# Second tile's relative scores copied head by head on GpSimd, and a new step order, in a two-layer attention kernel

### What is the reference?

```python
x = x + attention0(layernorm(x), ctx)     # relative positions, clipped at +-16, on keys and on values
x = x + moe_ffn(layernorm(x))             # top-1 of 4 experts, exact gelu, then a layer norm
x = x + attention1(layernorm(x), ctx)     # causal, masked
x = x + bit_linear(layernorm(x))          # ternary weight, 8-bit activations

# in attention0:
logits = einsum('bhqd,bhkd->bhqk', q, k) + einsum('bhqd,qkd->bhqk', q, rel_k)
w = softmax(logits)
o = einsum('bhqk,bhkd->bhqd', w, v) + einsum('bhqk,qkd->bhqd', w, rel_v)
```

### Which lines change?

GpSimd copies the second tile's relative scores out of `rel1`, head by head, so that one head's 256 keys lie next to each other: 12 heads go into the second half of three experts' first FFN weights, 4 heads into the buffer of the late weights. VectorE's sums of scores 8 to 15 read them there. The loads of the second half of the expert weights now wait, besides the first band, until all 16 scores steps of the first attention are done. The list of steps is in a new order, in both attentions.

```diff
+        by_head_w1 = w1_mem[:, 0:(E - 1) * C * I].rearrange("p (j f b k) -> p j f b k", f=2, b=2, k=S)[:, :, 1, :, :]
+        by_head_late = late_mem[:, LATE_FIRST:LATE_FIRST + RG * S].rearrange("p (h k) -> p h k", k=S)
+        W1_HEADS = 2 * C * (E - 1)
+        def rel_by_head(h):
+            return by_head_w1[:, h // 2, h % 2, :] if h < W1_HEADS else by_head_late[:, h - W1_HEADS, :]
...
             pool.dma_start(rows[:, 0, :], rows_in[0:D].partition_broadcast(P)).then_inc(rows_loaded[0], 16)
+            def turned(o, first, last):
+                return rel1[:, o, MARGIN:MARGIN + S, first:last]
+            pool.wait_ge(rel_loaded[1], 16 * RG)
+            Gp.tensor_copy(by_head_w1[:, 0:RG, :, :], turned(0, 0, H8).rearrange("p k (j b) -> p j b k", b=2)).then_inc(rel_turned, 1)
+            Gp.tensor_copy(by_head_w1[:, RG:RG + 2, :, :], turned(1, 0, RG).rearrange("p k (j b) -> p j b k", b=2)).then_inc(rel_turned, 1)
+            Gp.tensor_copy(by_head_late[:, :, :], turned(1, RG, H8).rearrange("p k h -> p h k")).then_inc(rel_turned, 1)
             Gp.tensor_copy(v0[:, :, :, DK:ROWS], step_v.unsqueeze(2).broadcast_to([P, T, H, STEPS])).then_inc(steps_ready, 1)
...
             pool.wait_ge(band_loaded[0], 16)
+            pool.wait_ge(scored, T * PAIRS)
             for e in range(E):
                 load_expert(e, 1)
...
-                            dve.wait_ge(rel_loaded[u], 16 * RG)
+                            if u == 0:
+                                dve.wait_ge(rel_loaded[u], 16 * RG)
+                            else:
+                                dve.wait_ge(rel_turned, 1)
...
+                    if n == PAIRS + RG:
+                        dve.wait_ge(rel_turned, 3)
...
-                        added = rel[u][:, h // H8, MARGIN:MARGIN + S, h % H8] if a < T else mask_add[:, u, 0:nk]
+                        added = mask_add[:, u, 0:nk] if a >= T else rel_by_head(h) if u else rel0[:, h // H8, MARGIN:MARGIN + S, h % H8]
```

The list of steps, cut to the stretch of the first attention and the start of the FFN:

```diff
-    scores 4, probs_T 0
-    scores 5, probs_T 1
-    scores 6
-    scores 7, sums 0, probs_T 2, b1 0, probs_T 3
-    scores 8
-    scores 9, inverse 0
-    scores 10, probs_T 4
-    scores 11, probs_T 5
-    scores 12, weigh 0, sums 1, probs_T 6, probs_T 7, unload 0
-    scores 13, inverse 1, probs_T 8, weigh 1, probs_T 9, probs_T 10, band_T 0, unload 1, sums 2
-    probs_T 11
-    scores 14, inverse 2, rel_v 0
-    scores 15, probs_T 12, out0 0, ffn_stats 0, probs_T 13, sums 3, values1 0, weigh 2, ffn_in 0
-    unload 2, probs_T 14, probs_T 15, router 0, inverse 3, unload 3, weigh 3, experts 0, keys1 0
-    up 0, up 1, band_T 1, up 2, gelu 0, rel_v 1, up 3, out0 1, up 4
+    scores 3, probs_T 0
+    scores 4, probs_T 1
+    scores 5, sums 0
+    scores 6, probs_T 2, probs_T 3
+    scores 7, inverse 0
+    scores 8
+    scores 9, probs_T 4, probs_T 5
+    scores 10
+    scores 11
+    scores 12, weigh 0, unload 0, probs_T 6, probs_T 7
+    scores 13
+    scores 14, weigh 1, band_T 0, sums 1, inverse 1, unload 1, b1 0
+    scores 15, sums 2, probs_T 8, sums 3, probs_T 9, rel_v 0, probs_T 10, probs_T 11, out0 0
+    inverse 2, probs_T 12, weigh 2, ffn_stats 0, probs_T 13, values1 0, ffn_in 0, probs_T 14, probs_T 15
+    unload 2, router 0, inverse 3, weigh 3, experts 0, unload 3, keys1 0, up 0, up 1
+    band_T 1, up 2, rel_v 1, up 3, out0 1, up 4, gelu 0, ffn_stats 1, up 5
```

More of the change, by code:

```diff
@@ L110 @@
     scores 2
-    scores 3
-    scores 4, probs_T 0
-    scores 5, probs_T 1
-    scores 6
-    scores 7, sums 0, probs_T 2, b1 0, probs_T 3
-    scores 8
-    scores 9, inverse 0
-    scores 10, probs_T 4
-    scores 11, probs_T 5
-    scores 12, weigh 0, sums 1, probs_T 6, probs_T 7, unload 0
-    scores 13, inverse 1, probs_T 8, weigh 1, probs_T 9, probs_T 10, band_T 0, unload 1, sums 2
-    probs_T 11
-    scores 14, inverse 2, rel_v 0
-    scores 15, probs_T 12, out0 0, ffn_stats 0, probs_T 13, sums 3, values1 0, weigh 2, ffn_in 0
@@ L131 @@
+    band_T 1, up 2, rel_v 1, up 3, out0 1, up 4, gelu 0, ffn_stats 1, up 5
+    ffn_in 1, up 6, router 1, up 7, experts 1, ffn_out 0, gelu 1, down 0, down 1
+    up 8, up 9, l1_stats 0, up 10, l1_in 0, gelu 2, up 11, gelu 3, up 12
+    l1_q 0, up 13, up 14
+    scores 16, up 15
     scores 17
     scores 18, down 2, down 3, probs_T 16, probs_T 17, ffn_out 1
-    scores 19
-    scores 20, l1_stats 1, probs_T 18
+    scores 19, probs_T 18
+    scores 20, l1_stats 1
     scores 21, probs_T 19
     scores 22, weigh 4, l1_in 1, sums 4
-    scores 23, inverse 4, l1_q 1, probs_T 20, probs_T 21
@@ L138 @@
-    scores 24, probs_T 22, unload 4, probs_T 23, sums 5
-    scores 25
+    scores 23, inverse 4, probs_T 20, l1_q 1, probs_T 21, probs_T 22, unload 4, sums 5
+    scores 24, probs_T 23
+    scores 25, inverse 5
     scores 26
-    scores 27, inverse 5, probs_T 24
-    scores 28, weigh 5, probs_T 25, unload 5, sums 6
+    scores 27, weigh 5, probs_T 24, unload 5
+    scores 28, sums 6, probs_T 25
     scores 29
-    scores 30
-    scores 31, probs_T 26, probs_T 27, out1 0, inverse 6, probs_T 28, probs_T 29, x3_stats 0, sums 7
@@ L146 @@
-    weigh 6, unload 6, quantise 0, probs_T 30, probs_T 31, inverse 7, unload 7, weigh 7, out1 1
-    x3_stats 1, quantise 1, finish 0, bit 0, bit 1, finish 1
+    scores 30, probs_T 26, out1 0, probs_T 27
+    scores 31, inverse 6, x3_stats 0, sums 7, probs_T 28, unload 6, weigh 6, quantise 0, probs_T 29
+    probs_T 30, probs_T 31, inverse 7, weigh 7, unload 7, out1 1, bit 0, x3_stats 1, quantise 1
+    finish 0, bit 1, finish 1
 """
@@ L344, in _program @@
         rel_loaded = [sem(f"rel_loaded{t}") for t in range(T)]
+        rel_turned = sem("rel_turned")
         w_written = [sem(f"w_written{t}") for t in range(T)]
```

### Where does the old version spend its time?

The page is one execution under the profiler, slowest core; times in us unless marked ns, Lnnn a source line. Parts: engine busy times, 40 slices in busy tenths (PEclk is TensorE's granted clock), DMA queues, the critical chain, the costliest instruction groups (busy, mean ns, idle before and its releaser), DMA issues.

```text
span 135.4 us, 2887 instructions; the slowest of 8 cores (132.0 to 135.4 us)
## 1 busy us (share of the span) xinstructions
PE 124.0 (92%) x1014; PEld 108.7 (80%) x1014; DVE 81.1 (60%) x322; ACT 61.3 (45%) x184; POOL 45.9 (34%) x67
## 2 busy tenths in 40 slices
PE   7989998969999999996999999999999979998961
PEld 7778787866768987895999989999998858895640
DVE  5854949999996586601123245305432898779691
ACT  3046277999958454013311010020068494998110
POOL 8579999974206410404004102300000212001620
PEclk9999999999999999999999999999999999999999
DMA  3899467999732999151790000000000000000002
GB/s 111 152 333 299 110 205 120 181 306 306 238 79 60 257 290 352 58 163 38 160 376 9 0 5 0 0 0 5 0 0 0 0 0 0 5 5 0 5 0 77
DMA packets 7370, 14.57 MB, mean 108 GB/s; under 512 B 1628, under 2 KB 3932, under 8 KB 7356
## 3 DMA queue, kind: packets, MB, share of 16 engines
q0 software_dynamic: 1840, 6.95, 17.9%
q1 hardware_dynamic: 4668, 6.20, 17.2%
q10 hardware_dynamic: 848, 1.24, 2.6%
HBM read 11.24 MB, written 2.87 MB: 104 GB/s over the span
## 4 chain that ended last, share of the span: by engine, by line
PE 45%; DMA 23%; ACT 10%; DVE 10%; issue 6%; SPq 3%; ACTq 0%; POOL 0%; DVEq 0%
PE PS L889 26%; ACT w L611 6%; DMA band<-w_scr 5%; PE PS L973 5%; PE PS L1087 5%; DMA w_scr<-rel 4%; DMA w_mem<-in_pack_q 4%; DMA rel<-e_scr 3%; DMA w_scr<-w 3%; ACT rel L611 3%; SPq L425 3%; PE PS L1002 3%; DVE sm L739 2%; DMA e_scr<-band 2%; PE PS L1022 2%
## 5 line engine op out<-in xcount | busy, mean ns | idle before, releaser
L611 ACT ACTIVATE rel<-sm,mx 128x256 f32<-128x256 f32 (+1 forms) x48 | 24.7, 551 | 9.2 <-DVE mx L739 7.0
L452 POOL TENSOR_TENSOR rs<-rs,minus_half 128x1 f32<-128x1 f32 x10 | 6.0, 597 | 58.1 <-DVE rs L667 58.0
L739 DVE CUSTOM_DVE_ANT_0 sm<-PS,rel 128x256 f32<-128x256 f32 x32 | 18.1, 621 | 0.6 <-issue 0.6
L973 PE MATMUL PS<-k,q 128*128 128x256 f32 x64 | 16.0, 382 | 0.3 <-DVE mx L739 0.3
L889 PE MATMUL PS<-w,w_mem 128*128 128x128 f32 x128 | 15.8, 278 | 0.0
L889 PE MATMUL PS<-rel,w_mem 128*128 128x128 f32 x128 | 15.6, 278 | 0.0
L889 PEld LDWEIGHTS PS<-rel,w_mem 128*128 128x128 f32 x128 | 14.9, 192 | 0.3
L889 PEld LDWEIGHTS PS<-w,w_mem 128*128 128x128 f32 x128 | 14.9, 192 | 0.2
L642 ACT ACTIVATE w<-PS 128x512 f32<-128x512 f32 x4 | 2.4, 597 | 27.3 <-PE PS L889 27.3
L1002 PE MATMUL PS<-const_mem,rel 128*128 128x128 f32 x80 | 12.4, 280 | 1.4 <-ACT rel L611 1.3
L739 DVE CUSTOM_DVE_ANT_0 sm<-PS,mask_add 128x256 f32<-128x256 f32 (+1 forms) x32 | 9.8, 353 | 5.5 <-issue 4.9
(11 more groups left out here) (168 smaller groups left out, 218.9 us busy)
## 6 DMA issues: line engine op xcount, KB each, us to landing
w_mem<-in_w POOLq DMA_DIRECT2D x8, 512.0 KB, 7.9
wf_mem<-in_wf POOLq DMA_DIRECT2D x1, 1024.0 KB, 9.0
rel<-e_scr SPq DMA_DIRECT2D x6, 158.0 KB, 3.4
e_scr<-band ACTq DMA_DIRECT2D x2, 384.0 KB, 4.1
band<-w_scr SPq DMA_DIRECT2D x2, 384.0 KB, 3.7
late_mem<-in_late POOLq DMA_DIRECT2D x1, 768.0 KB, 9.9
w_scr<-w SPq DMA_DIRECT2D x4, 158.0 KB, 3.5
w_scr<-rel SPq DMA_DIRECT2D x4, 158.0 KB, 4.0
```

What stands on the lines that cost most here:

```text
L452: Gp.tensor_tensor(rs[:, n:n + 1], rs[:, n:n + 1], minus_half[:, :], ALU.pow).then_inc(rs_ready, 1)
L611: ins = A.activation(dst, sm[:, n % S_RING, i, 0:nk], ACT.Exp, bias=mx[:, a, h:h + 1], scale=-1.0, accum_out=sums[:, a, h:h + 1])
L739: ins = V.tensor_tensor_reduce(out=sm[:, n % S_RING, i, 0:nk], in0=bank(n % S_RING)[:, i * S:i * S + nk], in1=added, scale=1.0, scalar=3.0 ...
L973: ins = TE.matmul(bank(n % S_RING)[:, i * S:i * S + nk], q, k, start=True, stop=True)
```

### How long did it take before?

| | |
|---|---|
| time, median of 3 runs | 138.6 us (137.93 to 138.61) |
| profiled execution, its own time | 137.21 us |
| span of its slowest core (of 8: 132.0 to 135.4) | 135.4 us |
| TensorE matmul busy | 124.0 us, 92% |
| VectorE busy | 81.1 us, 60% |
| ScalarE busy | 61.3 us, 45% |
| GpSimd busy | 45.9 us, 34% |
| granted TensorE clock in all 40 slices | 0.9 of full speed or more |

### Did it help?

The edit cost 5.8% of the run time.

The changed kernel takes 147.42 us (median of 4 runs) against 138.58 us for the kernel before: 1.0582 times as long, 95% interval 1.0523 to 1.0641. The prediction was 137.0 us, within 135.2 to 138.5.

A forecast was written before the change was run, and what follows sets the result against it. VectorE was taken to pace ScalarE in scores 8 to 15, and TensorE to be nearly full from 42 us. Gains of 1.26 + 0.3, about 1.6 us, gave 137.0 us, range 135.2 to 138.5.

The forecast's parts named there:

- The step that failed: GpSimd's copies of 4,096 elements, from some 26 to 31 us, just as scores 8 needs them, should hide.
- The first tile's band: In the first attention, this band lands as before; its transposes and copies still queue behind scores.
- The price of the copies: On GpSimd, at 0.63 us for 512 elements, copying 4,096 elements takes about 5 us.
- The sums: VectorE, scores 8 to 15: sixteen sums at 420 instead of 621 ns save 3.2 us; last exponential near 45 to 46 us.
- the first tile's chain: From the first tile's band to the first up step: not much shorter, 0.3 us gained together with the later order.
- TensorE is nearly full: From 42 us to the end of the FFN, TensorE has one plain gap, 1.26 us.
- The closing gap: TensorE's wait before the second tile's band transposes, for the band from DRAM, closes: 1.26 us gained.
- The store of that band: Second band's store and reload (6.08 and 4.11 us) start some 4 us earlier; expert loads running against the store return perhaps 2.
- The named way to lose: Moved first-tile steps delay the up steps by 2.5 us more than the closed gap gives: 139.8 us; chance of slower 0.13.

### Why was the prediction wrong?

The main cause of the loss is that GpSimd's new copies hold up one small instruction of VectorE. After the first four pairs of heads VectorE copies the 8 reciprocals of their row sums, each spread over 16 columns, from SBUF to SBUF. Before the change this took 0.23 to 0.63 us. In the changed kernel it took 7.6 to 8.7 us on six of eight cores, because it started while GpSimd was in its 7.9 us of copies; on the two cores where it came before them it took 0.23 us, and these ended at 135.7 and 136.3 us against 141.8 to 145.2. With that copy alone replaced by a reciprocal written straight to its place, the loss fell from 5.8% to 1.8% (interval 0.8% to 2.8%). With GpSimd's copies alone added to the kernel before (and the bias transfer moved out of their way), the kernel took 141.82 us instead of 138.13, and the cores with a held copy ended 3.0 to 5.5 us after the one without.

**The step that failed** is the one that put GpSimd's copies at nothing: they were to run from some 26 to 31 us, just in time for the second tile's sums, and "that should hide". They were priced as work on an engine with room to spare, and checked only against the sums that read them. What VectorE does in the same stretch was not asked. On the slowest core VectorE starts nothing between 28.02 and 34.99 us; ScalarE waited 6.42 us for the next sum and TensorE 7.28 us for the reciprocals; TensorE's granted clock then fell to half for two slices of 3.63 us, in which eight score matmuls took 3.31 us instead of 1.89. The first tile's band, which was forecast to land as before, was masked at 47.9 to 49.1 us on the six held cores and at 42.1 on the other two (39.8 to 42.6 in the kernel before). The two held cores that had no later wait for the second tile's band ended at 141.8 and 142.0 us, so the hold cost about 6 us; on the other four a wait of 1.25 to 2.66 us for that band came on top, and on the two slowest of them TensorE's granted clock fell once more behind it (to 0.7 and 0.8 in two slices).

The Trainium skill bears on this: "SBUF — State Buffer", section "Who interferes with whom", says that a copy of VectorE within SBUF can run in a mode that uses the port pair shared with GpSimd, and that whoever starts first makes the other block. The trace agrees on which instructions are held: the copy is, while sums (one input in PSUM) and copies out of PSUM (0.68 to 0.70 us) that start during GpSimd's copies are not. The page has the pair taken for one whole instruction; here VectorE's copy stayed out while GpSimd began four to six further instructions, so the measurement goes further. The port itself is the page's word; the runs show only the hold. The reciprocals of VectorE were not held either (0.19 us in the changed kernel, 0.95 us in their spread form).

**The price of the copies** was off too: estimated at 5 us from a copy with 1.2 ns an element, they took 7.9 us, 1.9 ns an element. They read elements 32 bytes apart; whether that is the reason was not tested.

**The sums** were priced rightly: 420 ns measured, 420 ns predicted, 3.2 us of VectorE's time in all. Their worth on the path was not there. The prediction let them bring the last exponential of the second tile from 50.1 to 45 or 46 us. It came at 45.7 to 48.7 us with the new order alone and the sums as slow as before, and no earlier, at 45.3 to 50.1, with the shorter sums in the same order, the hold removed and the loads as early as before. That last kernel (138.59 us against 138.13) is still 0.8% slower than the kernel before (interval 0.25% to 1.26%), not different from the new order alone at 1.1% (0.4% to 1.75%). The prediction gave the new order, with the first tile's chain, a gain of 0.3 us; alone it lost. VectorE and ScalarE got ahead of the first band, and TensorE then stood idle for it (1.2 to 2.8 us with the new order alone, at most 0.33 us in the kernel before) instead of working through scores. From the first band on TensorE is nearly full, as the prediction said, and there the new order adds about 0.7 us: 16.2 to 16.3 us to the first up step of the FFN against 15.4 to 15.6, on the cores whose clock stays full.

**The closing gap**, the prediction's largest gain, was the 1.26 us that TensorE waits before it transposes the second tile's band. It did not come. The store of that band was to start some 4 us earlier, the expert loads, held until the last sum, were to give back perhaps 2 us by running against it, and the band was still to be in time. With the hold of VectorE's copy removed the wait was 1.14 to 2.15 us on every core; with the expert loads also freed it was nil on every core. So the wait was for the held loads, but more through the reload of the band (5.3 to 7.9 us from its issue to its mask, against 5.1 at most with freed loads) than through its store. The store, 5.4 to 7.4 us before, took 8.4 to 11.4 with held loads, 7.0 to 9.9 with freed loads and 8.0 to 10.6 with the new order alone, so what lengthened it came mostly with the order; why was not tested. Freeing the loads took the loss from 1.8% to 0.8%, but the two intervals overlap: the end of the wait is shown, its worth in time is not. The kernel before had this wait on only two of its eight cores (1.26 and 0.41 us): the slowest one of that profile was not typical, and most of the gain was not there to be had.

**The named way to lose**, the moved steps delaying the up steps by 2.5 us more than the gap gives, for 139.8 us, has the right direction for the order, which alone cost 1% (139.06 us against 137.87), but it is not the main cause.

What is left open: whether the 0.95 us of the replacing reciprocal hides a small gain of the sums, and whether they pay in an order made for them; neither was tried.

### What carries over to other kernels?

Work moved to an idle GpSimd need not be free for VectorE: before pricing it, list what VectorE runs in the same stretch, and look for copies from SBUF to SBUF; here one was held for up to 8.7 us, through most of GpSimd's run. A reciprocal spread while it is written, or a copy out of PSUM, was not held here. Where a wait is to be removed, look for it on all cores first, and where a buffer is borrowed, ask what the load that it belongs to will collide with when it starts later.

### What did the runs show that was not expected?

VectorE's copy gets in between two GpSimd instructions only sometimes: with GpSimd's copies added alone and read by nobody, one that started at 29.22 us (core 6) was done after 0.95 us, as GpSimd passed from its first copy to its second, and on other cores of that run it waited 5.1 to 5.9 us through several such passages. An instruction of VectorE that multiplies two inputs from SBUF also grew, from 0.44 to 1.11 us, when it met an addition of GpSimd (the first band's mask on core 3 of the changed kernel, at 42.10 us). And the DMA queue, which issues in the order of the list, turned GpSimd's delay into a late store: with the unread copies in the old order, the first band's exponentials, which GpSimd never touches, went out at 39.5 us on the slowest core instead of about 32, behind a bias that GpSimd had still to cast.
